# Routing moved into the next tile, expert weights split in halves, and the Newton steps of the row norm placed behind the mask

**Profiler page.** The page is one execution under the profiler, slowest core; times in us unless marked ns, Lnnn a source line. Parts: engine busy times, 40 slices in busy tenths (PEclk is TensorE's granted clock), DMA queues, the critical chain, the costliest instruction groups (busy, mean ns, idle before and its releaser), DMA issues. The chain is left out here.

```text
span 3252.0 us, 58539 instructions
## 1 busy us (share of the span) xinstructions
PE 2885.8 (89%) x18114; PEld 1738.3 (53%) x18114; DVE 2595.4 (80%) x5475; ACT 2006.7 (62%) x2800; POOL 980.9 (30%) x809
## 2 busy tenths in 40 slices
PE   6889999999999999969798889988898758888887
PEld 2412222222222222245688778878887758888887
DVE  7668888888788888857687778787877669999997
ACT  1279998999899999910555555555555435554453
POOL 2200000000000000000244444444444457877786
PEclk9999999999999999979899999999999979999999
DMA  2193101001010100032000000000000145666564
GB/s 105 65 363 140 27 1 28 20 8 27 2 27 1 27 1 1 1 100 72 14 22 20 22 20 22 20 22 20 22 20 22 46 133 170 177 187 179 170 176 111
DMA packets 137689, 212.18 MB, mean 65 GB/s; under 512 B 15744, under 2 KB 118528, under 8 KB 132096
## 3 DMA queue, kind: packets, MB, share of 16 engines
q1 hardware_dynamic: 122944, 190.32, 18.2%
q0 software_dynamic: 14528, 19.40, 3.2%
HBM read 133.49 MB, written 76.19 MB: 64 GB/s over the span
## 5 line engine op out<-in xcount | busy, mean ns | idle before, releaser
L488 ACT ACTIVATE big<-ps,big 128x1024 f32<-128x1024 f32 x1024 | 1067.5, 1126 | 114.7 <-PE ps L586 114.6
L586 PE MATMUL ps<-big 128*128 128x512 f16 x2048 | 557.9, 383 | 17.8 <-DMA big<-qk_scr 13.1
L599 PE MATMUL ps<-big 128*32 128x512 f32 x4096 | 546.1, 605 | 20.0 <-ACT big L476 20.0
L543 DVE TENSOR_TENSOR big<-big 128x1024 f32<-128x1024 f32 x320 | 392.9, 1228 | 193.5 <-ACT big L488 172.7
L586 PEld LDWEIGHTS ps<-big 128*128 128x128 f16 x2048 | 146.7, 97 | 655.9 <-ACT big L488 429.7
L1177 ACT ACTIVATE big<-ps 128x512 f32<-128x512 f32 x256 | 153.0, 598 | 476.5 <-PE ps L1057 472.1
L1011 POOL TENSOR_TENSOR w_parts<-extra,w_parts 128x512 fp32r<-128x512 f32 x256 | 333.1, 1303 | 292.8 <-ACT w_parts L1193 249.0
L545 DVE TENSOR_TENSOR big<-big 128x1024 f32<-128x1024 f32 x320 | 397.0, 1241 | 11.0
L1550 POOL TENSOR_TENSOR e_parts<-big,e_parts 128x512 fp32r<-128x512 f32 x266 | 366.7, 1565 | 127.8 <-ACT e_parts L1637 127.5
L452 POOL COPY big<-big 128x512 f32 (+1 forms) x16 | 9.8, 613 | 1204.3 <-DVE big L526 1204.3
L1643 ACT ACTIVATE ps<-ps,big 128x256 f32<-128x256 f32 x312 | 141.0, 452 | 288.0 <-PE ps L1580 287.9
(11 more groups left out here) (199 smaller groups left out, 6053.7 us busy)
## 6 DMA issues: line engine op xcount, KB each, us to landing
big<-w_in SPq DMA_DIRECT2D x78, 1024.0 KB, 7.1
x_slots<-big SPq DMA_DIRECT2D x26, 1360.0 KB, 35.5
big<-qk_scr SPq DMA_DIRECT2D x64, 256.0 KB, 6.6
big<-x_slots SPq DMA_DIRECT2D x39, 260.0 KB, 2.7
qk_scr<-big SPq DMA_DIRECT2D x64, 128.0 KB, 1.9
big<-b_in SPq DMA_DIRECT2D x39, 128.0 KB, 2.3
big<-x_in SPq DMA_DIRECT2D x8, 512.0 KB, 8.4
big<-xT_in SPq DMA_DIRECT2D x4, 1024.0 KB, 10.0
```

What stands on the lines that cost most here:

```text
L488: nc.scalar.activation(probs[:, g % RING_P, 2 * (u % 2):2 * (u % 2) + 2, :], ps[:, at:at + 2, :], ACT.Exp, bias=bound[hb]).then_inc(exp_do ...
L543: nc.vector.tensor_tensor(out=tmp[g % 2], in0=a, in1=b, op=ALU.add).then_inc(sum_done, 1)
L586: last = nc.tensor.matmul(ps[:, at + a, :], kst[hb][:, P * k:P * k + P], qst[hb][:, 2048 * half + 512 * (u // (2 * GROUPS)):][:, 0:512], s ...
L599: last = nc.tensor.matmul(ps[32 * j:32 * j + 32, PS_O, :], vh[hb][:, 4 * r + j, :], probs[:, g % RING_P, j, :], start=(r == 0), stop=(r == ...
```

**Starting point.**

- median of three runs: 3255.58 us (3254.59 to 3257.79)
- profiled execution: its own time / span of the trace: 3253.84 / 3252.0 us
- mean granted TensorE clock: 0.959
- TensorE busy: 2885.8 us (89%)
- VectorE busy: 2595.4 us (80%)
- ScalarE busy: 2006.7 us (62%)
- GpSimd busy: 980.9 us (30%)

**Computes.**

```python
# x: (1, 256, 64, 64); t: its 4096 tokens of 256 channels
sim = jnp.einsum('bsd,btd->bst', q, k)               # 4096 x 4096
topk_vals, topk_idx = jax.lax.top_k(sim, 32)
probs = jax.nn.softmax(topk_vals, axis=-1)
t = t + jnp.einsum('bsk,bskd->bsd', probs, v_sel)    # v_sel: the rows of v at topk_idx
xf = (t - mean(t)) / jnp.sqrt(var(t) + 1e-5)         # over the channels
gate_logits = xf @ Wg + bg
top_w, top_i = jax.lax.top_k(gate_logits, 2)
top_w = jax.nn.softmax(top_w, axis=-1)
for e in range(8):
    h = jax.nn.gelu(xf @ W1[e] + b1[e], approximate=False)     # 256 -> 1024
    out = out + w_dense[:, e:e + 1] * (h @ W2[e] + b2[e])      # 1024 -> 256
t = t + out
```

**Change tried.** In the attention a tile's VectorE work is ordered anew. The output and the statistics of a tile come at chunk 4 of the search, together with the places of the tile before it. The Newton steps and the normalised row come a tile later, right behind the mask and ahead of the next search; its routing comes at chunk 3 of that search instead of ahead of the mask. TensorE turns the row before chunk 3 of the scores, with the logits behind that chunk and the prefix sums behind chunk 4. GpSimd takes over the cast of the places and the running count, scatters in the middle of its next tile and waits for the scatter at that tile's end; the two shares are made without the product. Tokens are loaded one tile later.

In the experts the weights of the up projection and those of the down projection have loads and waits of their own. ScalarE makes the high parts of the next slot's down weights between the GELUs, and those of the up weights of the slot after next behind all eight. GpSimd's order is four down pieces, the addition of a slot's rows, three up pieces. VectorE's piece comes behind the split of the next input, and its decoding behind the first operation on the output.

```diff
@@ -1015,33 +1031,44 @@
 
                 pool.wait_ge(row_ready, n + 1)
                 pool.sem_inc(pool_passed, 1)
+                nc.gpsimd.tensor_copy(pos, posf).then_inc(pos_ready, 1)
+                nc.gpsimd.tensor_tensor(out=hsum, in0=hsum, in1=hits, op=ALU.add).then_inc(hsum_ready, 1)
+                pool.wait_ge(pos_ready, n + 1)
+                pool.sem_inc(pool_passed, 1)
                 for a in range(2):
                     pool.indirect_dma_start(out=x_slots, out_offset=bass.IndirectOffsetOnAxis(ap=pos[:, a:a + 1], axis=0),
                                             in_=row[:, :], in_offset=None).then_inc(row_free, 16)
+
+            def row_again(n):
+
+                pool.wait_ge(row_free, n * 32 + 32)
+                pool.sem_inc(row_taken, 1)
 
             def tile(n, more=True, last=None):
                 for c in range(CH):
                     if c == CH // 2 and more:
                         split_q(n + 2)
                     second_part(n, c)
+                    if last is not None and c == CH // 2 - 1:
+                        scatter(last)
                 if last is not None:
-                    scatter(last)
-                    pool.wait_ge(row_free, last * 32 + 32)
-                    pool.sem_inc(row_taken, 1)
+                    row_again(last)
 
             for b in range(2):
                 split_q(b)
-            tile(0)
-            with pool.Fori(0, TT - 3) as i:
-                tile(i + 1, last=i)
             for b in range(2):
-                tile(TT - 2 + b, more=False, last=TT - 3 + b)
+                tile(b)
+            with pool.Fori(0, TT - 4) as i:
+                tile(i + 2, last=i)
+            for b in range(2):
+                tile(TT - 2 + b, more=False, last=TT - 4 + b)
             for n in range(HC):
                 raw, hi, lo = weight_part(e_parts[0], n)
                 pool.wait_ge(w_hi_ready, n + 1)
                 nc.gpsimd.tensor_tensor(out=lo, in0=raw, in1=hi.bitcast(F32), op=ALU.subtract).then_inc(w_split, 1)
-            scatter(TT - 1)
-            pool.wait_ge(row_free, 32 * TT)
+            for n in (TT - 2, TT - 1):
+                scatter(n)
+                row_again(n)
 
         @block.tensor
         def _(pe):
...
@@ -1118,32 +1145,29 @@
 
                 for c in range(LAG, CH):
                     values(n, c - LAG)
-                    if c == LAG and prev is not None and next_turns:
-                        gate_logits(prev)
-                    if c == LAG + 1 and not next_turns:
-                        turn_norm(prev)
-                    if c == CH - 1 and not next_turns:
-                        gate_logits(prev)
                     if c == CH - 1 and next_turns:
-                        if prev is not None:
-                            pe.wait_ge(gate_step, prev * GATE_STEPS + 1)
+                        if prev is not None and (not isinstance(prev, int) or prev > 0):
+                            pe.wait_ge(place_step, prev * PLACE_STEPS + (2 - PLACE_STEPS))
                         count_fails(n + 1, 1 - b)
                     turn(n, b, c)
                 values(n, LAG)
-                if prev is not None and next_turns:
-                    pe.wait_ge(fails_step, n + 2)
-                    places(prev)
                 values(n, LAG + 1)
 
                 for c in range(CH):
                     if c >= CH - LAG and next_turns:
                         turn(n + 1, 1 - b, c - (CH - LAG))
-                    if c == CH - 1 and scores_too:
-                        turn_norm(n)
+                    if c == 3 and prev is not None:
+                        turn_norm(prev)
                     if scores_too:
                         scores(n + 2, c)
+                    if c == 3 and prev is not None and scores_too:
+                        gate_logits(prev)
                     if c in (2, 3):
                         values(n, LAG + c)
+                    if c == 3 and prev is not None and not scores_too:
+                        gate_logits(prev)
+                    if c == (4 if scores_too else 7) and prev is not None:
+                        places(prev)
 
             for c in range(CH):
                 scores(0, c)
...
@@ -1208,21 +1232,20 @@
                             exponentials(n + 1, 1 - b, part)
                     else:
                         first_slot(c - LAG)
-                    if c == CH - 2 and not next_weights:
+                for c in range(CH):
+                    if c == 3 and prev is not None:
                         copy_norm(prev)
-                if prev is not None:
-                    gate_ratio(prev)
-                for c in range(CH):
                     if c >= CH - LAG and next_weights:
                         split_weights(n + 1, c - (CH - LAG))
                     if scores_too:
                         copy_scores(n + 2, c)
-                if scores_too:
-                    copy_norm(n)
+                    if c == 4 and prev is not None:
+                        gate_ratio(prev)
 
             def first_slot(c):
 
-                act.wait_ge(w_loaded[0], 32)
+                act.wait_ge(w1_loaded[0], 16)
+                act.wait_ge(w2_loaded[0], 16)
                 for n in (2 * c, 2 * c + 1):
                     raw, hi, lo = weight_part(e_parts[0], n)
                     nc.scalar.activation(hi, raw, ACT.Copy).then_inc(w_hi_ready, 1)
...
@@ -1331,23 +1354,29 @@
                 nc.vector.scalar_tensor_tensor(out=tok[b], in0=ps[:, PS_A, 0:C], scalar=total[b], in1=tok[b],
                                                op0=ALU.mult, op1=ALU.add).then_inc(o_done, 1)
 
-            def normalise(n, b):
-
-                ch = Chain(dve, ln_step, n * LN_STEPS + 1)
+            def statistics(n, b):
+
+                ch = Chain(dve, stats_step, n * STATS_STEPS)
                 dve.wait_ge(o_done, n + 3)
                 ch.link(nc.vector.bn_stats(stats, tok[b]))
                 pass_waits()
-                ch.link(nc.vector.bn_aggr(mv, stats))
+                ch.step(nc.vector.bn_aggr(mv, stats))
+                assert ch.n == STATS_STEPS
+
+            def normalise(n, b):
+
+                ch = Chain(dve, ln_step, n * LN_STEPS + 1)
+                dve.wait_ge(stats_step, n * STATS_STEPS + STATS_STEPS)
                 ch.link(nc.vector.tensor_scalar(var, mv[:, 1:2], LN_EPS, None, op0=ALU.add))
-                ch.link(nc.vector.tensor_scalar(rstd.bitcast(I32), var.bitcast(I32), 1, 0x7FFFFFFF,
+                ch.link(nc.vector.tensor_scalar(std.bitcast(I32), var.bitcast(I32), 1, 0x7FFFFFFF,
                                                 op0=ALU.logical_shift_right, op1=ALU.bitwise_xor))
-                ch.link(nc.vector.tensor_scalar(rstd, rstd, ROOT_SCALE, None, op0=ALU.mult))
+                ch.link(nc.vector.tensor_scalar(std, std, ROOT_SCALE, None, op0=ALU.mult))
                 for _ in range(ROOT_STEPS):
-                    ch.link(nc.vector.scalar_tensor_tensor(out=root, in0=rstd, scalar=rstd, in1=var, op0=ALU.mult, op1=ALU.mult))
+                    ch.link(nc.vector.scalar_tensor_tensor(out=root, in0=std, scalar=std, in1=var, op0=ALU.mult, op1=ALU.mult))
                     ch.link(nc.vector.tensor_scalar(root, root, -0.5, 1.5, op0=ALU.mult, op1=ALU.add))
-                    ch.link(nc.vector.tensor_tensor(out=rstd, in0=rstd, in1=root, op=ALU.mult))
+                    ch.link(nc.vector.tensor_tensor(out=std, in0=std, in1=root, op=ALU.mult))
                 dve.wait_ge(row_taken, n + 1)
-                nc.vector.tensor_scalar(row[:, 0:C], tok[b], mv[:, 0:1], rstd, op0=ALU.subtract, op1=ALU.mult).then_inc(norm_ready, 1)
+                nc.vector.tensor_scalar(row[:, 0:C], tok[b], mv[:, 0:1], std, op0=ALU.subtract, op1=ALU.mult).then_inc(norm_ready, 1)
                 ch.step(nc.vector.tensor_scalar(row[:, R_TOK:R_TOK + 1], row[:, R_TOK:R_TOK + 1], float(P), None, op0=ALU.add))
                 assert ch.n == LN_STEPS
 
@@ -1365,46 +1394,58 @@
                 ch.link(nc.vector.tensor_copy(wheref, where[:, 0:2]))
                 ch.step(nc.vector.tensor_scalar(hit[0], iota, wheref[:, 0:1], None, op0=ALU.is_equal))
                 ch.link(nc.vector.tensor_scalar(hit[1], iota, wheref[:, 1:2], None, op0=ALU.is_equal))
+                dve.wait_ge(hsum_ready, n + 1)
+                nc.vector.tensor_tensor(out=hits, in0=hit[0], in1=hit[1], op=ALU.add).then_inc(hits_ready, 1)
+                ch.step(nc.vector.tensor_copy(row[:, R_FIRST:R_FIRST + 1], wheref[:, 0:1]))
                 assert ch.n == GATE_STEPS
-                dve.wait_ge(place_step, n * PLACE_STEPS + 1)
-                nc.vector.tensor_tensor(out=hits, in0=hit[0], in1=hit[1], op=ALU.add).then_inc(hits_ready, 1)
 
             def place(n):
 
-                ch = Chain(dve, place_step, n * PLACE_STEPS + 1)
+                ch = Chain(dve, place_step, n * PLACE_STEPS)
                 dve.wait_ge(prefix_ready, n + 1)
                 for a in range(2):
```

(224 more changed lines are left out.)

9 lines of the change are left out of this document (4 added, 5 removed).

**Outcome.** Slower: a run takes 3.1% more time than it did.

The changed kernel takes 3354.9 us in the median of four runs (3350.26 to 3360.37) against 3255.09 us before: a ratio of 1.0307, 95% interval 1.0288 to 1.0325. It is slower by 100 us. The profiled execution took 3360.37 us, its span is 3358.5 us, the mean granted clock 0.945.

The account below looks back on a forecast made before the run. It took TensorE's waits, for the normalised row in attention and GpSimd's weight parts in the experts, as what the change moves. 3255.6 − 90 (attention) ± 40 (experts) gave 3165 us, between 3085 and 3255; faster 0.8.

Parts of the forecast that it names:

- The attention gains some 90 us: Attention's steady loop: most of TensorE's 2.75 us wait per tile for the normalised row goes, 3 us off about 31 tiles.
- way to the other side: Experts' decode stalls TensorE 2.1 us net per slot (+82 us), attention's stall merely moves (−30 us): 3307 us; slower 0.16.
- In the experts gain and loss are equal: Experts: 2.1 us gained from TensorE's wait for GpSimd, about the same lost by the decode's new place; within 40 us.
- Little slack on GpSimd: Experts' slots: GpSimd holds 12.95 us each against TensorE's 13.3 us, so there is little slack.

**Why the prediction was wrong.**

The main cause: the new order of the experts puts VectorE operations that work on SBUF between a slot's down projection and the splitting of the next hidden tiles, just where GpSimd now makes five weight pieces without a break (6.8 us). They wait for the end of that run, and TensorE, which needs the split tiles, waits 5.7 us per slot where it waited 2.1 us before. With the slower matrix products at a granted clock of 0.84 instead of 0.94 that costs 161 us between the first and the last GELU; the gain of some 55 us in the attention doesn't make up for it. With all three such operations taken out of the gap (decode, weight piece and scaling) the kernel took 3133.9 us instead of 3354.9, and with nothing changed but the run broken by a wait on GpSimd it took 3261.3.

- *The attention gains some 90 us, 3 us per tile, as most of TensorE's wait for the normalised row goes.* Right in its sign, too large, and the way was another. With the attention's change alone the kernel took 3194.0 us instead of 3251.0. A tile went from 31.85 us ((2597.8 − 1610.4)/31) to 30.17 us ((2545.5 − 1610.2)/31). TensorE's wait for the row fell from 2.75 to 36.8/25 = 1.5 us per tile, but a new one came, 28.6/24 = 1.2 us for the count of failed rows, so these two together are as long as the one was: the wait for the most part moved, as the forecast's way to the other side had it. With shorter waits gone TensorE stands 2.7 us per tile in the steady loop instead of 3.5 (its time not busy over 23 tiles: 61.27 and 79.87 us). The larger part came from TensorE itself: it is busy 27.8 us of a tile instead of 29.1, and the granted clock went from 0.96 to 1.00 of 2.4 GHz in the loop, where no wait of TensorE is now longer than 1.5 us and the longest was 3.6 us. That the sign came out rests in part on this gain, which the forecast hadn't counted.
- *In the experts gain and loss are equal, no change within 40 us.* This step failed: the experts lost 161 us. The gain was there, the wait for GpSimd at the head of the up projection went. The loss was set at the size of the gain, 2.1 us per slot; it was three times that, 5.7 us of waiting for the split hidden tiles and some 1.0 us of slower matrix products at the lower clock, so a slot grew by 4.5 us (15.5 to 20.0), not by 0. No working was given for setting the two equal.
- *The strongest way to the other side: the decode, held back by GpSimd's pieces, stalls TensorE by 4.2 us at every slot's start.* This was the mechanism, with two things missing. The 4.2 us was the wait behind three pieces, in which the decode stood before (its first operation took 3.5 or 4.9 us there in the steady slots, to the end of the run); the new order makes the run five long. And not the decode is special: moved away alone it left 3313.2 us, the weight piece moved away alone 3344.9 us, both 3298.2 us, because the next operation takes the wait over. So this way was priced too low as well: 82 us for the experts, where 161 were measured.
- *Little slack on GpSimd.* It was not the limit after all: it fell to 60% (240.47 of 400 us) because the GELUs that release its down pieces stood behind the stalled TensorE. The idle GpSimd is a consequence: with the gap emptied it was busy 352.92 of 400 us again. And adding a wait to it helped.

What the held operations have in common is told by the rows of the changed kernel (count, shortest/median/longest ns):

```profile
L1743 DVE CAST h_parts<-ps x312: 411/415/426, 2587.1 to 3341.2; 128x256 fp32r<-128x256 f32 x156
L1745 DVE TENSOR_TENSOR h_parts<-ps,h_parts x312: 423/424/427, 2587.5 to 3341.7; 128x256 fp32r<-128x256 f32 x156
L1757 DVE SCALAR_TENSOR_TENSOR big<-big,owner x39: 203/210/5709, 2599.7 to 3346.4; 128x2 f32<-128x2 f32 x39
L1751 DVE TENSOR_TENSOR e_parts<-big,e_parts x38: 691/4208/8029, 2595.4 to 3312.9; 128x512 fp32r<-128x512 f32 x38
```

The split of the hidden tiles reads PSUM and was never held (312 of each, 0.41 to 0.43 us from the shortest to the longest); the decode, which takes 0.2 us free, took up to 5.7 us, and VectorE's weight piece 0.69 to 8.03 us. The Trainium skill, "SBUF — State Buffer", section "Who interferes with whom", says that a VectorE instruction with two SBUF inputs contends with a GpSimd instruction that reads SBUF, and that tensor_scalar may contend too, through a mode that uses both ports. The traces agree on both kinds: the decode and the weight piece are of the first, the scaling of the second.

The same section says that the one that issues first has the shared ports for the whole instruction and the other blocks until it finishes. One GpSimd piece takes 6.8/5 = 1.36 us here, but the decode stood 5.04 us and, with the decode and the weight piece moved away, a slot's two scalings 5.47 us, each to the end of a run: what was measured is a wait for the run, not for one instruction. By the page's rule alone, an estimate, a held operation would wait one piece at most, 1.4 us. The measurement decides here; why VectorE is not let in between two pieces no run shows.

**What to carry to other kernels.**

Before an operation on VectorE is moved, look at what GpSimd does at the new place: if it works on SBUF in a row of instructions that are all ready, price the move at what is left of that row, for even a two-column operation. If taking one held operation away changes little, look at which operation now ends with the row, and empty the whole gap, or feed the gap from PSUM, or break the row with a wait. A wait added on an engine that is off the critical path can make the kernel faster.

**What the hardware showed that was not expected.**

- VectorE was held through up to five GpSimd instructions in a row (a two-column operation for up to 5.7 us), rather than let in between two of them. It is not without exception: in the kernel before, VectorE's weight piece ran in 0.68 us in the midst of a run of four pieces in 19 of its 38 slots, between the third piece and the fourth, and the run took 5.58 us where another such run took 5.26. What let it in there is open.
- The tables of ScalarE: between the GELUs of the kernel before stood 19 table loads of 1.28 us each, one in each of the 19 turns of its loop over pairs of slots; in the new order, where the first slot's GELUs stand ahead of the loop, there is a single one. What this is worth was not measured by itself.
